# Half weights first, in-place projections cut to two head pairs and 512 keys, and the order redone, in a causal attention layer on eight cores

## What was changed

Only the two head pairs of the first group are lifted, and only for the first 512 queries and the first 512 keys: 4 lifts. In their place three `proj` items for the first half of the channels are added, one for the first 512 queries and one for each of the first two blocks of 512 keys, with their DMAs. For the first block, only the two head pairs that were not lifted are stacked, pair by pair. The chunks from the second on get their queries by DMA. The weights of queries and keys are loaded by halves, the first half ahead of the identity and the edge mask, the second half after all keys. Pieces of the first chunk come in another order, the planner's constants are others, `MASKED` makes TensorE add the causal mask for two chunks (by two matmuls of 256 columns for each diagonal piece) where VectorE added it, and four wakes stand first in place of three.

```diff
@@ -52,6 +52,7 @@
 LANDED = 16
 TOP_ROW = P - PARTS
 QBUFS = 4
+LIFTED = 1
 VW = HD + 1
 NSUM = 32
...
@@ -131,27 +132,23 @@
 BANKS = 3
 
 
-def turn_of(oc, i):
-
-    return oc * QC + i
-
-
-
 def pieces(n):
 
     qc = CHUNKS[n][1]
-    return [("piece", n, p, j, kc, min(CH, (2 * j + 2) * P - kc * CH))
-            for j in range(qc * BPC, (qc + 1) * BPC) for kc in range(j // 2 + 1) for p in range(PAIRS)]
+    turns = [(j, kc, p) for j in range(qc * BPC, (qc + 1) * BPC) for kc in range(j // 2 + 1) for p in range(PAIRS)]
+    if n == 0:
+        turns.sort(key=lambda turn: (turn[0] > 1, turn[2] if turn[0] < 2 else 0))
+    return [("piece", n, p, j, kc, min(CH, (2 * j + 2) * P - kc * CH)) for j, kc, p in turns]
 
 
 
 PE_COLUMN, PAIR_OF_PASSES, PV_COLUMN, PV_FIXED, SWITCH = 0.4515, 858, 1.67, 20, 95
 ACT_COLUMN, ACT_FIXED, DVE_COLUMN, DVE_FIXED, DIAGONAL_FIXED = 0.836, 172, 1.041, 155, 230
 SIGNAL, BACK = 215, 160
-LOADED = {"k": (13000, 16700, 22500, 25700), "q": (7800, 29500), "v": 17400}
-QUEUE_FREE = 32000
-STACK_TIME, STAGE_TIME, QUERIES_TIME, LANDING = 6300, 1450, 3000, 2000
-LIFT_LEAD, K_LEAD, Q_LEAD = 14515, 17211, 8702
+LOADED = {"k": (11000, 13500, 17300, 19800), "q": (8000, 22300), "v": 14800}
+QUEUE_FREE = 24500
+STACK_TIME, STACK_HALF, STAGE_TIME, QUERIES_TIME, LANDING = 6300, 4000, 1450, 3000, 2000
+LIFT_LEAD, K_LEAD, Q_LEAD = 11026, 18015, 21543
 SHARED = ("shift", "sums", "turn_pair", "proj", "v")
 LAST_STAGES = {
...
@@ -159,12 +156,12 @@
     10: [("turn_deq", 0), ("linear_x", 1)], 12: [("moments", 0)], 14: [("linear", 0)],
     16: [("norm2", 0), ("turn_deq", 1)], 18: [("linear", 1), ("moments", 1), ("attn_x", 2), ("turn_heads", 2)],
     20: [("norm2", 1), ("attn_out", 2), ("norm1", 2)], 22: [("grid", (2,))]}
-WAKE_FIRST, WAKE_LINEAR = 3, 3
+WAKE_FIRST, WAKE_LINEAR = 4, 3
 DEPTH = 6
-EARLIER, LATER = {"waiting": 851, "urgent": 300, "piece": 218, "score": 0, "pv": -100}, 145
-WAKE_TIME, WAKE_MARGIN, LATER_FRONT, SPACING = 215, 100, 0, 433
-MASKED = ()
-BEHIND, LEAD = 600, 4000
+EARLIER, LATER = {"waiting": 200, "urgent": 853, "piece": 166, "score": 1, "pv": -117}, 1255
+WAKE_TIME, WAKE_MARGIN, LATER_FRONT, SPACING = 215, 100, -36, 5223
+MASKED = (1, 2)
+BEHIND, LEAD = -1500, 3574
 MORE_BANK = 6
 def rest():
 
@@ -198,9 +195,8 @@
     keys = lambda oc, i: [("proj", "k", oc, i, b) for b in range(2)]
     asked = lambda oc, i: [("proj", "q", oc, i, 0)]
     v = lambda i: [("v", i, b) for b in range(2)]
-    jobs = [*lift("k", 1, 0, 1), *v(0), *lift("q", 0, 2), *lift("k", 0, 2), *lift("q", 0, 3), *lift("k", 0, 3),
-            *lift("k", 1, 2, 3), *v(1), *keys(0, 1), *asked(0, 1), *v(2), *v(3), *asked(1, 0), *keys(1, 0),
-            *asked(1, 1), *keys(1, 1)]
+    jobs = [*lift("k", 0, 1), *keys(0, 0)[1:], *asked(0, 0), *keys(0, 0)[:1], *v(0), *v(1), *keys(0, 1), *asked(0, 1), *v(2), *v(3),
+            *asked(1, 0), *keys(1, 0), *asked(1, 1), *keys(1, 1)]
     queue = [(n, item) for n in range(len(CHUNKS)) for item in pieces(n)]
     clock = {"pe": 1500.0, "act": 2500.0, "dve": 9000.0, "pool": 9000.0}
     flat, done = [], {}
@@ -247,8 +243,8 @@
         _, _, p, j, kc, _ = item
         g, qc = CHUNKS[n]
         oc, d = divmod(g * PAIRS + p, OCP)
-        first = ("lift", "q", 0, d) if oc + qc == 0 else ("queries", n)
-        return first, ("lift", "k", kc, d) if oc == 0 and kc < 2 else ("stack", oc, kc)
+        first = ("lift", "q", 0, d) if n == 0 else ("queries", n)
+        return first, ("lift", "k", kc, d) if g == 0 and kc < LIFTED else ("stack", oc, kc)
 
     def piece_cost(item):
...
@@ -448,11 +444,12 @@
 
     flat += [("wake", WAKE_FIRST, 0)]
     clock["pe"] = LOADED["q"][0]
-    first = [*lift("q", 0, 0, 1), *lift("k", 0, 0, 1)]
+    first = [*lift("q", 0, 0, 1), *lift("k", 0, 0)]
     jobs[:0] = first
     for k in range(len(first)):
         fill(job_ready(0) + BACK)
         do_job(0)
+    flat.append(("edge",))
     while s_next < NSTEP or pv_next < NSTEP:
         now = clock["pe"]
...
@@ -702,18 +701,20 @@
         w_tmp = [a[:, QB - IC:] for a in (quant, power, shifted)]
 
 
+        def copies(oc, kc):
+
+            return TERMS * (PAIRS if oc == 0 and kc < LIFTED else 1)
+
         def low_made(t, oc, i, b):
 
-            return low_ready[t], turn_of(oc, i) if t == "q" else 2 * (turn_of(oc, i) - 1) + b + 1
+            return low_ready[t], TURNS[t].index((oc, i, b)) + 1
 
         def parts_read(engine, t, oc, i, b):
 
+            oc, i, b = TURNS[t][TURNS[t].index((oc, i, b)) - 1]
             if t == "k":
-                turn, b = divmod(2 * turn_of(oc, i) + b - 1, 2)
-                oc, i = divmod(turn, QC)
-                engine.wait_ge(stacked[oc][2 * i + b], TERMS * LANDED)
+                engine.wait_ge(stacked[oc][2 * i + b], copies(oc, 2 * i + b) * LANDED)
...
@@ -722,12 +723,12 @@
 
         def queries_ready(n, p):
 
-            return lifted("q", 0, n * PAIRS + p) if n < PAIRS else (queries_in[n], 2 * TERMS * LANDED)
+            return (queries_in[n], 2 * TERMS * LANDED) if n else lifted("q", 0, p)
 
         def keys_ready(g, p, kc):
 
             oc, d = divmod(g * PAIRS + p, OCP)
-            return lifted("k", kc, d) if oc == 0 and kc < 2 else (stacked[oc][kc], TERMS * LANDED)
+            return lifted("k", kc, d) if g == 0 and kc < LIFTED else (stacked[oc][kc], copies(oc, kc) * LANDED)
 
         def run(parts):
             for item in ORDER:
@@ -745,18 +746,23 @@
             def keys_of(k):
                 return xT[:, :, k * CH:(k + 1) * CH], by_block(x_t)[:, :, k * CH:(k + 1) * CH]
 
+            def half(t, src, oc):
+                return w[t][:, :, oc * P:(oc + 1) * P], by_block(src)[:, :, oc * P:(oc + 1) * P]
+
+            load(*half("q", qw, 0), q_in[0])
+            load(xqT[:, :, :CH], by_block(xq_t)[:, :, :CH], q_in[0])
             load(ident_raw, ident_d, ident_in)
+            load(*half("k", kw, 0), k_in[0])
+            load(*keys_of(0), k_in[0])
             load(edge_raw, edge_d[:, CH - 2 * P:], edge_in)
-            load(w["q"][:], by_block(qw), q_in[0])
-            load(xqT[:, :, :CH], by_block(xq_t)[:, :, :CH], q_in[0])
-            load(w["k"][:], by_block(kw), k_in[0])
-            load(*keys_of(0), k_in[0])
             load(*keys_of(1), k_in[1])
             load(w["v"][:], by_block(vw), v_in)
             load(*keys_of(2), k_in[2])
             load(*keys_of(3), k_in[3])
             load(xqT[:, :, CH:], by_block(xq_t)[:, :, CH:], q_in[1])
             load(cut[:], cut_d, cut_in)
+            load(*half("q", qw, 1), w_in["q"])
+            load(*half("k", kw, 1), w_in["k"])
             load(bias[:, 0], fb.partition_broadcast(P), bias_in)
 
             def stage(t, oc, i):
@@ -772,8 +778,12 @@
                         sp.wait_ge(*low_made(t, oc, i, b))
                     else:
                         sp.wait_ge(high_ready, HIGH_NUMBER[t, oc, i, b] + 1)
-                    load(k_st[oc][term * TERM_ROWS:(term + 1) * TERM_ROWS, :, kc * CH:(kc + 1) * CH].bitcast(F32),
-                         parts[t][:, part].bitcast(F32), stacked[oc][kc])
+                    rows, keys = slice(term * TERM_ROWS, (term + 1) * TERM_ROWS), slice(kc * CH, (kc + 1) * CH)
+                    if oc == 0 and kc < LIFTED:
+                        for d in range(PAIRS, OCP):
+                            load(k_st[oc][rows, d, keys].bitcast(F32), parts[t][d:P:OCP, part].bitcast(F32), stacked[oc][kc])
+                    else:
+                        load(k_st[oc][rows, :, keys].bitcast(F32), parts[t][:, part].bitcast(F32), stacked[oc][kc])
 
             def queries(n):
 
@@ -847,6 +857,8 @@
                     once(q_in[i], 2 * LANDED if i == 0 else LANDED)
                 else:
                     once(k_in[2 * i + b], 2 * LANDED if i + b == 0 else LANDED)
+                if oc:
+                    once(w_in[t], LANDED)
                 pe.wait_ge(*free_for(item))
                 x, at = (xqT if t == "q" else xT), (i * (1 if t == "q" else 2) + b) * CH
                 for ic in range(IC):
@@ -1051,14 +1063,16 @@
         def _(act):
             act.wait_ge(ident_in, LANDED)
             nc.scalar.activation(ident_r[:], ident_raw, ACT.Copy).then_inc(ident_set, 1)
-            act.wait_ge(edge_in, LANDED)
-            nc.scalar.activation(edge_r[:, CH - 2 * P:], edge_raw, ACT.Copy).then_inc(edge_ready, 1)
+
+            def round_edge():
+                act.wait_ge(edge_in, LANDED)
+                nc.scalar.activation(edge_r[:, CH - 2 * P:], edge_raw, ACT.Copy).then_inc(edge_ready, 1)
 
             def proj(t, oc, i, b):
 
                 item = ("proj", t, oc, i, b)
                 act.wait_ge(*made(item))
-                if turn_of(oc, i) > 1 or b:
+                if TURNS[t].index((oc, i, b)):
                     parts_read(act, t, oc, i, b)
                 nc.scalar.activation(parts[t][:, 0], slot(item)[:, 0], ACT.Copy).then_inc(high_ready, 1)
                 earlier = low_made(t, oc, i, b)[1] - 1
...
```

(24 more changed lines are left out.)

## The computation

```python
def _L0_attn_ref(x, qw, kw, vw, ow):           # x is (4, 2048, 256), 16 heads of 16 channels
    b, s, d = x.shape
    Q = split_heads(x @ qw, HEADS)             # channel c belongs to head c % 16
    K = split_heads(x @ kw, HEADS)
    V = split_heads(x @ vw, HEADS)
    score = jnp.einsum('bhqd,bhkd->bhqk', Q, K) / jnp.sqrt(jnp.float32(d))
    causal = jnp.tril(jnp.ones((1, 1, s, s), dtype=score.dtype))
    score = score - NEG * (1.0 - causal)
    weights = jax.nn.softmax(score, axis=-1)
    attn = jnp.einsum('bhqk,bhkd->bhqd', weights, V)
    return merge_heads(attn) @ ow

def _L0_ffn_ref(x, weight, bias):
    ...
    xq, xs = _mx_quantize(x2)                  # blocks of 32, FP6 grid, one scale for each block
    wq, ws = _mx_quantize(w2)
    xd = (xq * xs[..., None]).reshape(x2.shape)
    wd = (wq * ws[..., None]).reshape(w2.shape)
    out = xd @ wd.T + bias
    return out.reshape(*batch_shape, -1)

x = L0_attn_x
x = _layernorm(x + _L0_attn_ref(x, L0_attn_qw, L0_attn_kw, L0_attn_vw, L0_attn_ow), axis=-1)
x = _layernorm(x + _L0_ffn_ref(x, L0_ffn_weight, L0_ffn_bias), axis=-1)
```

## Where the time went without the edit

| what | before |
| --- | --- |
| median of three runs | 350.55 us |
| profiled execution, its time | 350.8 us |
| its span, slowest core (core 4) | 349.0 us |
| spans of the eight cores | 342.3 to 349.0 us |
| TensorE busy | 331.7 us (95%) |
| VectorE busy | 256.8 us (74%) |
| ScalarE busy | 190.1 us (54%) |
| GpSimd busy | 91.2 us (26%) |
| first matmul of a `scores` item | at 68.8 us |
| DMA, `k_st` from `parts_k`, from issue to landing | 5.6 us |

### One profiled run, no edit

The page is one execution under the profiler, slowest core; times in us unless marked ns, Lnnn a source line. Parts: engine busy times, 40 slices in busy tenths (PEclk is TensorE's granted clock), DMA queues, the critical chain, the costliest instruction groups (busy, mean ns, idle before and its releaser), DMA issues. The chain is left out here.

```text
span 349.0 us, 5781 instructions; the slowest of 8 cores (342.3 to 349.0 us)
## 1 busy us (share of the span) xinstructions
PE 331.7 (95%) x2052; PEld 184.6 (53%) x2052; DVE 256.8 (74%) x525; ACT 190.1 (54%) x388; POOL 91.2 (26%) x123
## 2 busy tenths in 40 slices
PE   5799999999999999999999999999999998999784
PEld 2145377655564545545555454556554465675552
DVE  7352977798898889897778768776867179846764
ACT  2133333374375368664768775574876656756313
POOL 9700003234334110034240013331001413513432
PEclk9699999999999999999999999999999999999989
DMA  5940008475564660000116000000000000000001
GB/s 108 273 117 0 0 1 150 96 139 87 122 92 66 74 92 1 2 0 21 30 48 183 2 0 0 4 1 2 0 2 0 3 2 3 0 32 32 1 0 60
DMA packets 11004, 16.10 MB, mean 46 GB/s; under 512 B 1504, under 2 KB 5600, under 8 KB 10976
## 3 DMA queue, kind: packets, MB, share of 16 engines
q1 hardware_dynamic: 10976, 15.73, 22.0%
HBM read 8.26 MB, written 2.62 MB: 31 GB/s over the span
## 5 line engine op out<-in xcount | busy, mean ns | idle before, releaser
L1119 ACT ACTIVATE probs<-psum 128x512 f32<-128x512 f32 (+4 forms) x302 | 150.2, 558 | 79.3 <-PE psum L943 76.2
L1254 DVE TENSOR_REDUCE tops<-psum 128x2 f32<-128x1024 f32 x96 | 113.4, 1220 | 21.7 <-PE psum L911 21.1
L943 PE MATMUL psum<-q_st,k_st 128*128 128x512 f32 (+7 forms) x432 | 107.9, 347 | 0.0
L911 PE MATMUL psum<-k_st,q_st 126*128 126x512 f32 (+1 forms) x320 | 100.6, 404 | 1.1 <-DVE tops L1254 0.9
L943 PEld LDWEIGHTS psum<-q_st,k_st 128*128 128x128 f32 x432 | 67.4, 189 | 54.1 <-ACT probs L1119 35.9
L1392 POOL TENSOR_TENSOR probs<-probs,cut 128x256 uint32<-128x256 uint32 x64 | 47.9, 751 | 141.2 <-ACT probs L1119 141.1
L1249 DVE CUSTOM_DVE_ANT_0 psum<-psum,edge 128x256 f32<-128x256 f32 (+1 forms) x128 | 68.5, 583 | 16.3 <-PE psum L911 15.6
L964 PE MATMUL psum<-probs,v_st 128*17 128x512 f32 (+7 forms) x864 | 78.0, 440 | 1.5 <-POOL probs L1392 1.5
L911 PEld LDWEIGHTS psum<-k_st,q_st 126*128 126x128 f32 x320 | 53.6, 190 | 30.8 <-DVE tops L1254 12.4
L964 PEld LDWEIGHTS psum<-probs,v_st 128*17 128x17 f32 x864 | 15.2, 96 | 27.7 <-ACT probs L1119 11.8
L1371 POOL TENSOR_TENSOR parts_k<-w_fT,parts_k 128x512 fp32r<-128x512 f32 x6 | 7.7, 1281 | 54.8 <-ACT w_fT L1067 54.8
(11 more groups left out here) (84 smaller groups left out, 221.5 us busy)
## 6 DMA issues: line engine op xcount, KB each, us to landing
k_st<-parts_k SPq DMA_DIRECT2D x18, 256.0 KB, 5.6
q_st<-q_parts SPq DMA_DIRECT2D x36, 64.0 KB, 2.5
xT<-in_x_t SPq DMA_DIRECT2D x4, 512.0 KB, 10.9
q_parts<-parts_q SPq DMA_DIRECT2D x3, 512.0 KB, 5.6
xqT<-in_xq_t SPq DMA_DIRECT2D x2, 512.0 KB, 10.8
x_res<-in_x_own SPq DMA_DIRECT2D x1, 1024.0 KB, 6.9
out<-x_res SPq DMA_DIRECT2D x3, 256.0 KB, 2.1
w_q<-in_qw SPq DMA_DIRECT2D x1, 256.0 KB, 5.0
```

The lines of the kernel that those rows point to most:

```text
L911: last = nc.tensor.matmul(slot(item)[:, half, :keys], q_st[:TOP_ROW, n % QBUFS, p, half, at:at + P], k[:TOP_ROW, pair, kc * CH:kc * CH + k ...
L943: last = nc.tensor.matmul(slot(use)[:, 0, at * cols:(at + 1) * cols], k[:, pair, kb * P:(kb + 1) * P], q_st[:, n % QBUFS, p, half, columns ...
L1119: nc.scalar.activation(probs[:, s % PROBS, h + 1 - n:h + 1, columns(s)], slot(use)[:, 0, :n * cols].rearrange("p (h q) -> p h q", h=n), AC ...
L1254: last = nc.vector.tensor_reduce(top, slot(item)[:, :, :keys], AX_X, ALU.max)
```

## On the chip

Change in run time: -2.8%.

The kernel takes 340.28 us after the change (median of four runs, 339.35 to 341.11) against 350.23 us before in the same comparison: a ratio of 0.9715 with an interval of 0.9686 to 0.9744, 10 us less. The profiled execution took 341.11 us, and its slowest core is core 1.

What follows compares the result with a forecast made beforehand. The prediction took TensorE as the bound. Net work 5 us less, loads 1.4 us, clock and wake 1 us and VectorE 1 us made about 8.4 us less: 342.3 us, between 338.5 and 348.0.

Steps and rivals of the forecast that it cites:

- an earlier start: Front, up to the first lifts: less data ahead of the keys saves 1.4 us, earlier queries and a fourth wake 1 us.
- less work for TensorE: TensorE's queue after 18.84 us: eight lifts go, three projections and the masks of two chunks come in, net 5 us less.
- the 384 KB: Loads ahead of the first keys, 9 to 18 us: two half weights and the edge moved away save 1.4 us.
- the clock: First lifts, at an averaged granted clock of 0.62: earlier queries and a fourth wake may save 1 us more.
- 14.6 us of lifts: TensorE's queue: eight lifts go, at 1.83 us each, which removes 14.6 us.
- 5 us of projections: TensorE's queue: three projections come in, with steps nearer 1.6 us than the listed 1.88 us, adding 5 us.
- 4.5 us of masks: TensorE, masks of two chunks: 16 diagonal pieces, each with two more matmuls of 256 columns, add 4.5 us.
- VectorE's relief: VectorE loses about 12 subtractions and the masks of two chunks; near a limit, this was taken to save 1 us.
- the first one: TensorE bounds the kernel, so what leaves its queue after 18.84 us leaves the total nearly whole.
- The way to the other side: Front: later keys 512 to 1023 starve VectorE, pieces run late, wakes fill TensorE, about 353 us; chance of slower 0.07.

## Review

### Why the prediction was right, and which of its terms missed

The prediction said 342.3 us (its terms add up to 342.15) and the kernel takes 340.28 us, inside the range of 338.5 to 348.0. The direction and the two sources, an earlier start and less work for TensorE, were right. The sum came out near because errors of its terms partly cancelled, and that part is luck.

**Main cause.** The kernel is 10 us faster because its key lifts start earlier, after query lifts at full clock and without filler wakes between the two, which is worth 4.6 us, and because three projections take the place of eight lifts on TensorE, which is worth 7.6 us; the planner's new constants give 2.2 us back (all three by ratio). With the new start alone in the kernel before, the time fell from 350.3 to 346.0 us (ratio 0.9869). With the three projections and the new order of the first chunk's pieces as well, but the planner's old constants and no masks on TensorE, it fell to 338.2 us (ratio 0.9653). With the new constants and the masks on TensorE it is 340.3 us (ratio 0.9715). The 2.2 us back are clear of noise, though not by much: the intervals are 0.9624 to 0.9683 and 0.9686 to 0.9744. The two parts don't simply add: with the old loads and three wakes put back into the kernel after, it took 341.7 us (ratio 0.9778), 2.2 us more and not 4.6.

**The start was under-sized.** The prediction took 1.4 us for the 384 KB that no longer stand ahead of the keys and 1 us for the clock, 2.4 us together. In the kernel before the new start gives 4.6 us. On the slowest cores of the two profiles the 5.0 us of earlier key lifts are three things: queries that arrive 1.7 us earlier (9.21 against 10.89 us), query lifts of 3.66 in place of 6.26 us, 2.6 us, and seven filler wakes of 1.76 us that went, of which a wait of 0.96 us for keys took about half back. This split belongs to these two cores, as the arrival differs from core to core; over all eight cores the first query lifts start 1.2 us earlier in the mean. The clock was the term furthest off on that core, 2.6 us where 1 us was taken. Before, TensorE waited 4.36 us for the queries on that core, the granted clock from 9 to 18 us was 0.62, and matmuls took 1061 ns (median) where the next ones, at a granted clock of 1.00, take 592: the 1.2 and 2.4 GHz levels. With six wakes first in place of three in the kernel before and nothing else changed, the clock was 1.00 there on all cores, the lifts took 3.66 us, and the kernel was 1.4 us faster (ratio 0.9961), which shows the mechanism. In the Trainium skill, "TensorE: Matmul & The Clock Gate", Part 1, the default state is the throttled one and activity releases it, with 1.2 and 2.4 GHz as the two levels; the traces here agree, by the granted clock of 0.62 and then 1.00 and by these durations. Its section "HAM oscillation — how this bites in real kernels" tells of waits for DMA that bring the low clock back, which is what the wait for queries shows here too. The seven filler wakes weren't counted at all, though they stood between the query lifts and the key lifts. The kernel after has none there under either load order, which is the likely reason (an estimate: 4.6 less 1.8 us) that the start is worth only 2.2 us in it.

**The work was near in its total and wrong in its terms.** The prediction removed 14.6 us of lifts, added 5 us of projections and 4.5 us of masks, and took 1 us for VectorE's relief: 6 us less. Measured is 5.4 us (4.7 us between the slowest cores of the profiles). The projections alone were worth 7.6 us against the 9.6 us of the sum. The price of a projection was about right: two that follow each other at 17.43 and 19.25 us, with the next item at 20.97 us, step by 1.8 and 1.7 us, 5.3 us for three. The masks were charged 4.5 us, less part of the 1 us for VectorE. Their pairs of matmuls step by 0.24 us in the trace, 3.9 us for 16. With the masks back on VectorE in the very same order the kernel took 340.5 us (ratio 0.9721, interval 0.9675 to 0.9767, against 0.9715), so moving them cost nothing that can be measured. The new planner constants, which the prediction put at nothing, cost some 2.4 us: that same kernel, with its masks on VectorE, differs from the one at 338.2 us only by these constants and the order that they make. The step that failed is the first one, that what enters or leaves TensorE's queue shows up one for one. It holds for a delay of all that follows (before, span less start of the key lifts is 329.0 to 330.5 us on all eight cores, over starts from 12.87 to 19.20 us). It doesn't hold for matmuls between 44 and 87 us, where VectorE takes the maxima of the same pieces: with the masks back on VectorE, 1.5 us less of TensorE's work there met 2.1 us more of VectorE's, and TensorE waited 1.1 us for VectorE's masked maxima, a wait that the kernel after doesn't have there.

**A busy TensorE was partly busy with fillers.** After the change TensorE is 95% busy as before, and 24 more of its records are wakes. With the 21 filler wakes of the front left out the kernel took 340.9 us (ratio 0.9749 against 0.9715), not less than 340.3; waits of about 0.4 us for VectorE stood in their place, and on five of eight cores the granted clock fell, on one of them to 0.79 to 0.85 between 44 and 64 us. So part of the projections' gain was turned into waits that fillers cover. That is a likely reason for 7.6 in place of 9.6 us; it was not isolated.

**The way to the other side didn't happen.** The prediction feared that the second 512 keys, now behind a projection, two copies, a subtraction and a stack DMA, would leave VectorE without pieces and take the time to 353 us. VectorE did wait, as this row of its waits from 0 to 70 us on the slowest core of the kernel after shows (us in total, times, longest):

```profile
DVE psum L1263 <- PE psum L923: 12.8, 4, 9.6
```

But TensorE had projections of keys and values to do in that time, showed no idle time from 18 to 44 us, and came to its first score at 63.6 us, where it was 68.8 us before.

**Open.** Which of the new constants costs the 2.2 us was not separated, nor was the order that they make told from their planning for masks on TensorE. By span less start, over 1 us of it is the order; the rest may be the luck of early loads. The kernel with the old ones reached its first score at 55.9 us, the new one at 61.1 us on cores that started alike, and made up most but not all of it after that.

### What to carry to other kernels

When every core's span less its start is the same, microseconds at the front are worth their full size: look at the core that gets its first data last, and count the wait, the low clock after it and the fillers planned around it as separate terms. Don't price matmuls from TensorE's busy share alone; where VectorE reads each result and fillers are among the busy time, a load put on or taken from TensorE can be worth nothing, and a run that moves it with the order held fixed shows whether it is. After a structural change, run it once with the old tuning as well: here the old constants were the better ones, by 2.2 us.

### What the runs showed of the hardware

The same first load of a program lands at very different times on the eight cores: in the kernel before, the first query lifts, which wait for it, started at 7.52 us on core 0 and at 11.00 us on core 3, with the core's DMA engines busy for 94 to 101% of the time from 9 to 18 us on all cores. Which cores are late changes from run to run: in two executions of the kernel before on one chip, core 0 spanned 342.0 and 348.7 us.

The wait that brings the clock down is not the same in each case. In the kernel before, waits of 2.63, 3.79, 4.11, 4.17 and 4.36 us for the first queries were followed by query lifts of 5.36, 6.12, 5.98, 6.51 and 6.26 us. After 2.20 us there, and after 2.82 us in the kernel after, they took 3.67 us. With the old loads in the new kernel a wait of 2.25 us was enough for 5.20 us.
